# Summing the last chunk of a softmax's denominators on VectorE instead of TensorE, in a fused Perceiver block

## The chip, the core and the metric

The kernel runs on one core of a Trainium2 chip. A core has TensorE (matrix products, which it writes to the eight banks of PSUM), VectorE, ScalarE and GpSimd, and queues for transfers between HBM and SBUF; here SyncE (SP) and GpSimd issue them. The engines run side by side and wait for each other by semaphores only. The metric is the device time of one execution in microseconds, the median of several runs.

## What is computed

Three sublayers, each behind a layer norm and added to the input: a cross-attention of 256 queries (8 heads of 64) over 4416 keys (4096 of a context, 64 of a prompt, 256 of the input), a causal self-attention with 16 heads, and a mixture of experts (one base expert and eight routed ones). The change lies at the end of the first. Cut to that:

```python
def xattn(x, context, prompt, w_prompt, w_img, w_q, w_k, w_v, w_out, b_out):   # x is layer-normed
    q = x @ w_q
    ctx = concatenate([context, prompt @ w_prompt, x @ w_img])                 # 4096 + 64 + 256 rows
    k, v = ctx @ w_k, ctx @ w_v
    qh, kh, vh = split(q), split(k), split(v)                                  # 8 heads of 64
    attn = softmax(einsum('hid,hjd->hij', qh, kh) * 64 ** -0.5)
    out = einsum('hij,hjd->hid', attn, vh)
    return merge(out) @ w_out + b_out

x = x + xattn(layernorm(x), ...)
x = x + causal_attention(layernorm(x), ...)
x = x + experts(layernorm(x), ...)
```

## The kernel before, in words

The eight heads are worked off as four pairs (`PAIRS`); the two heads of a pair lie in the two halves of the 128 partitions. The keys are cut into 35 tiles of 128 (the last has 64 rows), nine chunks of four tiles (chunk 8 has the tiles 32, 33 and 34) and, per pair, `NU` = 18 units of two tiles; unit `u` = 18p + j counts them over all pairs. Scores are kept transposed, with keys on the partitions and the 256 queries of each head along the row. A unit goes through four engines:

- TensorE forms the scores (`scores`, L1315) in two banks, one per head.
- VectorE subtracts the queries' maxima from them and writes the result into one of five SBUF buffers, `ering[u % 5]` (`sub_unit`, L928).
- ScalarE takes the exponential there in place (`exp_unit`, L696), which counts up `e_ready`, once for each head.
- TensorE multiplies the values with it, into the bank `PV` that gathers a pair (`attend`, L1330).

The softmax's denominators are the sums of these exponentials over all keys. For pairs 0 to 2 GpSimd adds up every unit, elementwise, into `esum` or `esum_odd` (`esum[p % 2]`, 128 partitions by head, tile half and query, L564). `spread_den` then lets TensorE multiply that with a matrix of ones, which adds over the partitions and lays the sum on all 64 partitions of a head (L1356).

In the last pair (units 54 to 71) GpSimd doesn't do all of it. `PE_QUADS` (L69) names the chunks 2, 5 and 8, whose exponentials TensorE sums itself with a matrix of ones, right behind their value products in `attend_chunk` (L1343): the tile t goes to the 32 partitions of the column group t % 4 of the bank `DEN`, which gathers over the three chunks. `SUMMED` (L70) lists the units that are left to GpSimd; the last of them is unit 69. When the last chunk is in, VectorE copies `DEN` to SBUF (`den_copy`, L932 to L934), and `spread_den(PAIRS - 1)` (L1347) forms in `DEN`, anew, the ones product over `esum_odd` (its two tile halves, two heads, four products) and the product of the copy with `gsel`, which picks one row of each column group (L1359, two products). An fp32 product shows as two instructions in the trace.

Then `normalise_last` (L950) takes, for each half of the queries, the reciprocal of `DEN` (L956) and multiplies ScalarE's copy of `PV` (`sums_out`, L710) with it (L959). The out-projection (L1393) waits for that.

The order of each engine's instructions is written out by hand. In the last pair TensorE does, for each chunk g, the scores of units 2g and 2g + 1, then the value products of chunk g - 1; chunk 8's follow behind the loop, and `spread_den` behind them. VectorE does for each chunk the two subtractions and, for 3 to 6, a quarter of the reciprocals of the pair before (L941), with its product (L948) behind the last of them. GpSimd goes through its list, and behind it waits for the last value products, sets v2 and wc to zero or one (L567, L568), waits for the sums, clears nbx (L571, which lies on the buffers of `ering`) and issues the transfer of wc in four parts (L574). ScalarE, behind its last exponential, copies `PV`, loads a table and, once the sums are done, builds two masks over old buffers (L746) and takes the square roots of the next norm. SP waits for the last value products and then issues the weights of the first four experts.

Of the kernel before, what the change touches and what calls it, by code (L numbers as in the profile page):

```python
# [22 lines left out]
T, C = 256, 256  # L23
# [42 lines left out]
LOOK_ORDER = [(c, k) for c in (NCH - 1, *range(NCH - 1)) for k in range(4)]  # L66

NU = 2 * NCH
PE_QUADS = (2, 5, 8)  # L69
SUMMED = [p * NU + j for p in range(PAIRS) for j in range(NU) if p + 1 < PAIRS or j // 2 not in PE_QUADS]  # L70

DIRECT = {p * NU + 2 * g for p in (0, 2) for g in (1, 3, 5, 7)}
VG = [(_jt, min(_jt + 2, JT)) for _jt in range(0, JT, 2)]
# [18 lines left out]
def before(p, g):  # L92

    return (p, g - 1) if g else (p - 1, NCH - 1)
# [24 lines left out]
def perceiver(nc, x, ctxT, promptT, w_prompt, w_img, w_q, w_k, w_v, w_out, b_out, wdT, ups, w_c,  # L119
              gate_w, base_wgu, base_wd, exp_wgu, exp_wd, rope, out):  # L120
    with ExitStack() as stack:
        sem_of = {}

        def sem(name):
            sem_of[name] = stack.enter_context(nc.semaphore(name))
            return sem_of[name]
# [185 lines left out]
        st_done, mid_ready, e_ready, pv_done = sem("st_done"), sem("mid_ready"), sem("e_ready"), sem("pv_done")  # L312
        rden_ready = sem("rden_ready")
        summed = sem("summed")
        quad_done = sem("quad_done")
        den_out, pv_out, db_done, ot_ready = sem("den_out"), sem("pv_out"), sem("db_done"), sem("ot_ready")
        xo_done, xb_ready = sem("xo_done"), sem("xb_ready")
        kb_done, k2r_ready, k2_ready, q2r_ready = sem("kb_done"), sem("k2r_ready"), sem("k2_ready"), sem("q2r_ready")
# [80 lines left out]
        def head(h):  # L399
            return slice(64 * h, 64 * h + 64)  # L400
# [118 lines left out]
        @block.gpsimd  # L519
        def _(pool):  # L520
            pool.memset(ident[:], 0.0).then_inc(const_ready, 1)
            pool.memset(mask[:], 0.0).then_inc(const_ready, 1)
            pool.memset(ones[:], 1.0).then_inc(const_ready, 1)
            pool.memset(epst[:], EPS).then_inc(const_ready, 1)
            for e in range(E):
                pool.memset(iota8[:, e:e + 1], float(e)).then_inc(const_ready, 1)
            pool.wait_ge(const_ready, 4 + E)
            pool.affine_select(out=ident[:, :], in_=ident[:, :], compare_op=ALU.not_equal, fill=1.0, base=0,
                               pattern=[[-1, P]], channel_multiplier=1).then_inc(const_ready, 1)

            pool.affine_select(out=mask[:, P:2 * P], in_=mask[:, P:2 * P], compare_op=ALU.is_ge, fill=NEG, base=0,
                               pattern=[[-1, P]], channel_multiplier=1).then_inc(const_ready, 1)

            for c in range(NCH - 1):
                cols = slice(c * CHUNK, (c + 1) * CHUNK)
                pool.wait_ge(chi, 2 * c + 1)
                if c >= 2:
                    pool.wait_ge(crlo, c - 1)
                pool.tensor_tensor(c1l[:, cols], raw[:, c, 0, :], c1h[:, cols].bitcast(F32),
                                   ALU.subtract).then_inc(c1lo, 1)  # L540
                if c:
                    pool.wait_ge(chi, 2 * c + 2)
                    pool.wait_ge(c1lo, c + 1)
                    pool.tensor_tensor(cr[REST:P, cols], raw[0:REST, c, 1, :], cr[0:REST, cols].bitcast(F32),
                                       ALU.subtract).then_inc(crlo, 1)

            for n in SUMMED:
                p, j = divmod(n, NU)
                tiles, r = unit(j)
                part = slice(0, len(tiles))  # L550
                acc_e = esum[p % 2][0:r, :, part, :]
                if j == 0:
                    continue
                pool.wait_ge(e_ready, 2 * n + 2)
                if j == 1:
                    if p:
                        pool.wait_ge(summed, summed_to(n) - 2)
                    if p >= 2:
                        pool.wait_ge(db_done, p - 1)
                    pool.tensor_tensor(acc_e, ering[(n - 1) % RING][:, :, :, :], ering[n % RING][:, :, :, :],  # L560
                                       ALU.add).then_inc(summed, 2)
                else:
                    pool.wait_ge(summed, summed_to(n) - 1)
                    pool.tensor_tensor(acc_e, acc_e, ering[n % RING][0:r, :, part, :], ALU.add).then_inc(summed, 1)  # L564

            pool.wait_ge(pv_done, PAIRS * JT)
            pool.memset(v2[:, :, :, :], 1.0).then_inc(pad_ready, 1)  # L567
            pool.memset(wc[:, :, :], 0.0).then_inc(wc_zero, 1)  # L568
            pool.wait_ge(quad_done, len(PE_QUADS))
            pool.wait_ge(summed, len(SUMMED))  # L570
            pool.memset(nbx[:, :, :, :], 0.0).then_inc(pad_ready, 1)  # L571
            pool.wait_ge(wc_zero, 1)
            for r in range(4):
                pool.dma_start(wc[32 * r:32 * r + AD, :, :],  # L574
                               w_c.rearrange("(g r d) c -> r d g c", g=AG, r=4)[r]).then_inc(wc_in, 16)
            for k in range(3):
                pool.wait_ge(guh, k + 1)
                whole, part = gate_up_pieces(0, gu_l, gt_l)[k]
                pool.tensor_tensor(part, whole, gate_up_pieces(0, gu_h, gt_h)[k][1].bitcast(F32),
                                   ALU.subtract).then_inc(gul, 1)  # L580
# [5 lines left out]
        def _(act):  # L586
# [155 lines left out]
            act.wait_ge(pv_done, PAIRS * JT)  # L742
            act.wait_ge(summed, len(SUMMED))
            act.wait_ge(quad_done, len(PE_QUADS))
            for m, src in ((maskr, mask[:, P:2 * P]), (identr, ident[:, :])):
                act.activation(m[:, :, :], src.rearrange("p (a k) -> p a k", a=1).broadcast_to([P, 4, P]),  # L746
                               ACT.Copy).then_inc(mask_ready, 1)
# [68 lines left out]
        def _(dve):  # L816
# [115 lines left out]
            def den_copy():  # L932
                dve.wait_ge(quad_done, len(PE_QUADS))
                dve.tensor_copy(den[:, :], DEN[:, :]).then_inc(den_out, 1)  # L934

            def invert(p, part):

                if part == 0:
                    dve.wait_ge(den_kept, p + 1)
                q = slice(part * T // 4, (part + 1) * T // 4)  # L940
                ins = dve.reciprocal(rden[:, q], den[:, q])  # L941
                if part < 3:
                    ins.then_inc(rden_ready, 1)
                else:
                    link(ins)
                    dve.wait_ge(rden_ready, 3 * (p + 1))
                    dve.wait_ge(pv_out, p + 1)
                    dve.tensor_tensor(ot[:, p, :], pvs[:, :], rden[:, :], ALU.mult).then_inc(ot_ready, 1)  # L948
# [12 lines left out]
            for p in range(PAIRS):  # L961
                for g in range(NCH):
                    ahead, u = p + 1 < PAIRS, p * NU + 2 * g
                    if ahead:
                        keys_lo(p + 1, next_chunk(g))
                    if ahead and p and g == 0:
                        look_max(p + 1, next_chunk(g), 0)
                        look_max(p + 1, next_chunk(g), 1)
                    if u not in DIRECT:
                        sub_unit(u)  # L970
                    if ahead and not (p and g == 0):
                        look_max(p + 1, next_chunk(g), 0)
                        look_max(p + 1, next_chunk(g), 1)
                    if p and 3 <= g < 7:
                        invert(p - 1, g - 3)
                    if ahead:
                        look_max(p + 1, next_chunk(g), 2)
                        look_max(p + 1, next_chunk(g), 3)
                    sub_unit(u + 1)
                if p + 1 < PAIRS:  # L980
                    pair_max(p + 1)
            den_copy()
            normalise_last()


# [170 lines left out]
        def _(pe):  # L1156
# [39 lines left out]
            def bank_free(*what):  # L1196

                if free_when[what]:
                    pe.wait_ge(*free_when[what])
                return bank_at[what]  # L1200
# [146 lines left out]
            def spread_den(p):  # L1347

                pe.wait_ge(summed, summed_to(NU * (p + 1) - 1))
                last = p == PAIRS - 1  # L1350
                if last:
                    pe.wait_ge(den_out, 1)
                ps = DEN if last else bank_free("den", p)
                for t in range(2):
                    for h in range(2):
                        ins = mm(ps[head(h), 0:T], ones[:, 0:64], esum[p % 2][:, h, t, :], start=(t == 0), stop=(t == 1 and not last))  # L1356
                if last:
                    for h in range(2):
                        ins = mm(ps[head(h), 0:T], gsel[:, :], den[:, h * T:(h + 1) * T], start=False, stop=True)  # L1359
                ins.then_inc(db_done, 1)  # L1360

            for p in range(PAIRS):
                for g in range(NCH):
# [18 lines left out]
                        spread_den(p - 1)  # L1382
                    if g and not ahead:
                        attend_chunk(*before(p, g))
            attend_chunk(PAIRS - 1, NCH - 1)
            spread_den(PAIRS - 1)


            pe.wait_ge(wout_in, 16)
# [225 lines left out]
```

## Time and profile before

| | us |
|---|---|
| median of 3 runs | 435.96 |
| lowest and highest | 435.26, 436.57 |
| the profiled execution | 435.10 |
| its span, first to last instruction | 433.1 |
| TensorE busy | 413.1 |
| VectorE busy | 323.4 |
| ScalarE busy | 239.1 |
| GpSimd busy | 177.2 |

The page gives for each engine its busy time and share of the span. Its chain of waits goes back from the last instruction: at each step to what released it or, where it waited for nothing, to the instruction ahead of it on its engine; what stands in the chain is what set the time. The timeline lists the instructions of an engine in order of time and merges repeats. PE is TensorE, PEld its weight loads, DVE VectorE, ACT ScalarE, POOL GpSimd, SPq the queue of SyncE. L with a number is a line of the kernel.

### The profile page before, as it was taken

The page shows a single profiled execution, that of the slowest core. Times are in us where ns is not written, and L with a number is a line of the kernel's source. Part 1 is how long each engine was busy: PE and PEld are TensorE (multiplying, and loading weights), DVE is VectorE, ACT ScalarE, POOL GpSimd, SP SyncE. Part 2 cuts the span into 40 slices and gives each one's busy share as a digit, 9 for nine tenths or more (in the row PEclk, how much of TensorE's full clock was granted, in tenths as well). Part 3 has the DMA queues.
Part 4 walks back from the last instruction along what each step waited for, and adds up shares of the span by engine and source line. Part 5 has one row for each costly group of instructions (what it writes and reads, how often), then busy time and mean ns, then how long its engine had stood idle before and what let it go on. Part 6 is the DMA issues. An engine that isn't in the chain of part 4 may idle for free.

```text
span 433.1 us, 9025 instructions
## 1 busy us (share of the span) xinstructions
PE 413.1 (95%) x3573; PEld 334.9 (77%) x3573; DVE 323.4 (75%) x596; ACT 239.1 (55%) x451; POOL 177.2 (41%) x105
## 2 busy tenths in 40 slices
PE   3999999999999999999999899999899999999997
PEld 2788776666677787876676666477689999999997
DVE  4568647888976878758999667458359899998883
ACT  4566365555554455453455566524647867777651
POOL 2455103888846655727788678902300000000000
DMA  8990000000000000001000000499101645550000
GB/s 250 264 296 2 1 2 2 0 2 2 0 2 2 2 2 0 2 2 51 2 0 2 2 2 2 145 307 366 53 2 22 220 173 207 207 208 2 2 0 26
DMA packets 18921, 30.63 MB, mean 71 GB/s; under 512 B 2432, under 2 KB 14208, under 8 KB 18880
## 3 DMA queue, kind: packets, MB, share of 16 engines
q1 hardware_dynamic: 18752, 29.79, 21.4%
q8 instruction: 29, 0.48, 0.5%
q0 software_dynamic: 128, 0.26, 0.3%
q14 instruction: 12, 0.10, 0.1%
HBM read 29.79 MB, written 0.26 MB: 69 GB/s over the span
## 4 chain that ended last, share of the span: by engine, by line
PE 89%; DVE 5%; ACT 3%; issue 1%; DMA 1%; POOL 1%; DVEq 0%; POOLq 0%; ACTq 0%
PE bank L1330 14%; PE bank L1315 12%; PE bank L1224 11%; PE bank L1213 9%; PE bank L1544 6%; PE bank L1549 6%; PE bank L1545 5%; PE bank L1234 5%; PE bank L1567 3%; PE bank L1566 3%; PE bank L1569 2%; PE bank L1408 2%; PE bank L1180 1%; DVE ering L928 1%; DVE mx L881 1%
## 5 line engine op out<-in xcount | busy, mean ns | idle before, releaser
L881 DVE TENSOR_REDUCE mx<-bank 128x1 f32<-128x512 f32 (+1 forms) x144 | 87.6, 659 | 22.6 <-PE bank L1234 22.3
L928 DVE TENSOR_TENSOR ering<-bank,mb 128x512 f32<-128x512 f32 (+1 forms) x128 | 79.3, 664 | 23.9 <-PE bank L1315 19.2
L696 ACT ACTIVATE ering<-ering 128x512 f32<-128x512 f32 (+1 forms) x128 | 74.2, 614 | 26.3 <-DVE ering L928 26.2
L564 POOL TENSOR_TENSOR esum<-esum,ering 128x1024 f32<-128x1024 f32 (+1 forms) x32 | 74.4, 2324 | 15.4 <-ACT ering L696 12.9
L564 POOL TENSOR_TENSOR esum_odd<-esum_odd,ering 128x1024 f32<-128x1024 f32 (+1 forms) x26 | 61.0, 2346 | 28.0 <-ACT ering L696 26.6
L1330 PE MATMUL bank<-ering,v 128*64 128x256 f32 (+1 forms) x560 | 68.8, 386 | 2.0 <-ACT pvs L710 2.0
L1315 PE MATMUL bank<-qh,ks 64*128 64x256 f32 (+1 forms) x560 | 64.3, 289 | 0.9 <-DVE ering L928 0.8
L648 ACT ACTIVATE ks<-bank 128x512 fp32r<-128x512 f32 (+1 forms) x36 | 20.9, 580 | 75.3 <-PE bank L1224 75.3
L1330 PEld LDWEIGHTS bank<-ering,v 128*64 128x64 f32 (+1 forms) x560 | 37.2, 136 | 25.2 <-ACT ering L696 5.2
L1315 PEld LDWEIGHTS bank<-qh,ks 64*128 64x128 f32 (+1 forms) x560 | 48.0, 184 | 10.4 <-issue 7.9
L1544 PE MATMUL bank<-xh,gu_l 128*128 128x256 f32 x180 | 47.2, 284 | 0.0
L1545 PE MATMUL bank<-xh,gu_h 128*128 128x256 f32 x180 | 47.1, 283 | 0.0
L1315 PE MATMUL bank<-ql,ks 64*128 64x256 f32 x280 | 39.8, 278 | 0.0
L1549 PE MATMUL bank<-xl,gu_h 128*128 128x256 f32 x180 | 36.4, 283 | 0.0
L875 DVE TENSOR_TENSOR ks<-bank,ks 128x512 fp32r<-128x512 f32 (+1 forms) x36 | 23.9, 664 | 15.3 <-ACT ks L648 15.0
L1544 PEld LDWEIGHTS bank<-xh,gu_l 128*128 128x128 f32 x180 | 34.5, 192 | 0.1
L1545 PEld LDWEIGHTS bank<-xh,gu_h 128*128 128x128 f32 x180 | 34.5, 192 | 0.0
L789 ACT ACTIVATE hid_h<-hid 128x256 fp32r<-128x256 f32 (+1 forms) x54 | 22.3, 413 | 16.1 <-DVE hid L1096 11.1
L1234 PE MATMUL bank<-ks,qh 64*128 64x512 f32 (+1 forms) x144 | 30.6, 441 | 0.6 <-DVE ks L875 0.4
L1566 PE MATMUL bank<-wd_h,hid_h 128*128 128x256 f32 x108 | 30.1, 283 | 0.0
L1567 PE MATMUL bank<-wd_l,hid_h 128*128 128x256 f32 x108 | 30.1, 283 | 0.0
L1549 PEld LDWEIGHTS bank<-xl,gu_h 128*128 128x128 f32 x180 | 28.1, 192 | 0.1
(210 smaller groups left out, 880.4 us busy)
## 6 DMA issues: line engine op xcount, KB each, us to landing
wgu<-exp_wgu SPq DMA_DIRECT2D x8, 1408.0 KB, 6.7
wd<-exp_wd SPq DMA_DIRECT2D x8, 640.0 KB, 7.4
wdt_s<-wdT SPq DMA_DIRECT2D x3, 1024.0 KB, 9.6
raw<-ctxT SPq DMA_DIRECT2D x3, 512.0 KB, 7.4
wgu<-base_wgu SPq DMA_DIRECT2D x1, 1408.0 KB, 6.7
raw<-ctxT SPq DMA_DIRECT2D x5, 256.0 KB, 7.7
wd<-exp_wd SPq DMA_DIRECT2D x16, 64.0 KB, 7.1
wd<-base_wd SPq DMA_DIRECT2D x1, 640.0 KB, 9.0
```

Source lines behind the costliest of these rows:

```text
L564: pool.tensor_tensor(acc_e, acc_e, ering[n % RING][0:r, :, part, :], ALU.add).then_inc(summed, 1)
L696: act.activation(e, e, ACT.Exp, scale=XD ** -0.5).then_inc(e_ready, 1)
L881: dve.tensor_reduce(mx[:, k, c:c + 1], bank_at["look", p, c, k][:, 0:keys_of(c)], AX_X, ALU.max).then_inc(pr_max, 1)
L928: dve.tensor_tensor(ering[u % RING][0:r, h, 0:n, :], bank_at["scores", u, h][0:r, 0:n * T].rearrange("p (n t) -> p n t", n=n), top_of, ALU ...
L1224: ins = mm(ps[:, 0:w], s[:, cols], m[:, chunk], start=(t == 0), stop=(t == len(terms) - 1))
L1234: mm(to[h][:, 0:w], qh[head(h), p, qt * P:(qt + 1) * P], high[head(h)], start=True, stop=True).then_inc(pr_done, 1)
L1315: ins = mm(to[h][0:r, t * T:(t + 1) * T], k[head(h)], q[head(h), p, :], start=(i == 0 and u not in DIRECT), stop=(i == 2))
L1330: ins = mm(PV[64 * h:64 * h + 64, 0:T], v[0:r, jt, d0:d0 + XD], ering[u % RING][0:r, h, t, :], start=(jt == 0), stop=(jt == JT - 1))
L1544: mm(o, parts[ct][1], xh[:, ct, :], start=(ct == 0), stop=False)
L1545: mm(o, parts[ct][0], xh[:, ct, :], start=False, stop=False)
L1549: ins = mm(o, parts[ct][0], xl[:, ct, :], start=False, stop=(ct == CC - 1))
L1566: mm(o, hh, wh, start=(i == 0), stop=False)
```

## The change

TensorE sums only chunks 2 and 5 of the last pair. VectorE sums chunk 8: behind its last subtraction it adds the two tiles of unit 70 into a part of `esum[0]`, which is free by then, and adds unit 71's one tile (64 rows) to that (`sum_last`). With chunk 8 out of `DEN`, VectorE's copy of it moves ahead, to between the subtractions of units 68 and 69, and the product of the copy with `gsel` to ahead of the last value products (`spread_quads`). Behind these, `spread_last` adds the ones products over GpSimd's two halves, then waits for VectorE's sum and adds the two over that. GpSimd and ScalarE, which reuse the buffers, wait for that sum too.

```diff
-PE_QUADS = (2, 5, 8)
-SUMMED = [p * NU + j for p in range(PAIRS) for j in range(NU) if p + 1 < PAIRS or j // 2 not in PE_QUADS]
+PE_QUADS = (2, 5)
+SUMMED = [p * NU + j for p in range(PAIRS) for j in range(NU) if p + 1 < PAIRS or j // 2 not in (*PE_QUADS, NCH - 1)]
...
             pool.wait_ge(quad_done, len(PE_QUADS))
+            pool.wait_ge(last_sum, 1)
             pool.wait_ge(summed, len(SUMMED))
             pool.memset(nbx[:, :, :, :], 0.0).then_inc(pad_ready, 1)
...
             act.wait_ge(quad_done, len(PE_QUADS))
+            act.wait_ge(last_sum, 1)
...
+            def sum_last():
+                u = PAIRS * NU - 2
+                total = esum[0][:, :, 0, :]
+                dve.wait_ge(e_ready, 2 * u + 2)
+                link(dve.tensor_tensor(total, ering[u % RING][:, :, 0, :], ering[u % RING][:, :, 1, :], ALU.add))
+                r = rows_of(JT - 1)
+                dve.wait_ge(e_ready, 2 * u + 4)
+                dve.tensor_tensor(total[0:r], total[0:r], ering[(u + 1) % RING][0:r, :, 0, :], ALU.add).then_inc(last_sum, 1)
...
                     if p and 3 <= g < 7:
                         invert(p - 1, g - 3)
+                    if not ahead and g == 7:
+                        den_copy()
...
-            den_copy()
+            sum_last()
             normalise_last()
...
             def spread_den(p):
                 pe.wait_ge(summed, summed_to(NU * (p + 1) - 1))
-                last = p == PAIRS - 1
-                if last:
-                    pe.wait_ge(den_out, 1)
-                ps = DEN if last else bank_free("den", p)
+                ps = bank_free("den", p)
                 for t in range(2):
                     for h in range(2):
-                        ins = mm(ps[head(h), 0:T], ones[:, 0:64], esum[p % 2][:, h, t, :], start=(t == 0), stop=(t == 1 and not last))
-                if last:
+                        ins = mm(ps[head(h), 0:T], ones[:, 0:64], esum[p % 2][:, h, t, :], start=(t == 0), stop=(t == 1))
+                ins.then_inc(db_done, 1)
+
+            def spread_quads():
+                pe.wait_ge(den_out, 1)
+                for h in range(2):
+                    mm(DEN[head(h), 0:T], gsel[:, :], den[:, h * T:(h + 1) * T], start=True, stop=False)
+
+            def spread_last():
+                parts = (esum[1][:, :, 0, :], esum[1][:, :, 1, :], esum[0][:, :, 0, :])
+                pe.wait_ge(summed, len(SUMMED))
+                for t, part in enumerate(parts):
+                    if t == 2:
+                        pe.wait_ge(last_sum, 1)
                     for h in range(2):
-                        ins = mm(ps[head(h), 0:T], gsel[:, :], den[:, h * T:(h + 1) * T], start=False, stop=True)
+                        ins = mm(DEN[head(h), 0:T], ones[:, 0:64], part[:, h, :], start=False, stop=(t == 2))
                 ins.then_inc(db_done, 1)
...
+            spread_quads()
             attend_chunk(PAIRS - 1, NCH - 1)
-            spread_den(PAIRS - 1)
+            spread_last()
```

## Rows read from the trace of the kernel before

**Rows 1.** The page: busy time of each engine; the chain's shares by engine.

```profile
PE 413.1 (95%) x3573; PEld 334.9 (77%) x3573; DVE 323.4 (75%) x596; ACT 239.1 (55%) x451; POOL 177.2 (41%) x105
...
PE 89%; DVE 5%; ACT 3%; issue 1%; DMA 1%; POOL 1%; DVEq 0%; POOLq 0%; ACTq 0%
```

**Rows 2.** The chain in order of time, 255 to 300: start, us, what.

```profile
266.60 0.99 PE bank L1343 x8
...
272.35 3.42 PE bank L1330 x28
275.78 1.97 PE bank L1343 x6
277.75 0.02 issue
277.77 0.70 DVE den L934
278.47 0.14 issue
278.61 1.08 PE bank L1356 x8
279.69 0.43 PE bank L1359 x4
280.12 3.82 PE bank L1393 x16
```

**Rows 3.** Timeline, 264 to 300, a weight load: start, us, what, [idle before].

```profile
276.69 0.14 PEld L1343 LDWEIGHTS bank<-ering,ones 64*32 64x32 f32 x2 [0.84 <-issue]
```

**Rows 4.** Timeline of VectorE, 244 to 285.

```profile
265.92 0.43 DVE L948 TENSOR_TENSOR ot<-pvs,rden 128x256 f32<-128x256 f32 x1
...
268.64 2.48 DVE L928 TENSOR_TENSOR ering<-bank,mb 128x512 f32<-128x512 f32 x4 [1.09 <-POOL esum_odd L564]
272.11 1.94 DVE L928 TENSOR_TENSOR ering<-bank,mb 128x512 f32<-128x512 f32 x4 [0.98 <-PE bank L1315]
277.77 0.69 DVE L934 COPY den<-bank 128x512 f32<-128x512 f32 x1 [3.72 <-PE bank L1343]
280.16 0.96 DVE L956 RECIPROCAL rden<-bank 128x128 f32<-128x128 f32 x1 [1.70 <-PE bank L1359]
281.15 0.29 DVE L959 TENSOR_TENSOR ot<-pvs,rden 128x128 f32<-128x128 f32 x1
```

**Rows 5.** Timeline of ScalarE, 244 to 285.

```profile
269.36 2.42 ACT L696 ACTIVATE ering<-ering 128x512 f32<-128x512 f32 x4 [1.15 <-DVE ering L928]
272.83 1.84 ACT L696 ACTIVATE ering<-ering 128x512 f32<-128x512 f32 x4 [1.04 <-DVE ering L928]
...
283.69 0.29 ACT L590 ACTIVATE sd<-ag,epst 128x1 f32<-128x1 f32 x1 [4.69 <-DVE ag L832]
```

**Rows 6.** Timeline of GpSimd: 244 to 285; of 273.7 to 276, its last sum.

```profile
266.17 9.97 POOL L564 TENSOR_TENSOR esum_odd<-esum_odd,ering 128x1024 f32<-128x1024 f32 x4 [1.50 <-ACT ering L696]
...
273.79 2.35 POOL L564 TENSOR_TENSOR esum_odd<-esum_odd,ering 128x1024 f32<-128x1024 f32 x1
...
276.09 0.95 POOL L567 MEMSET v<- 128x1024 f32 x1
276.98 0.95 POOL L568 MEMSET wc<- 128x1024 f32 x1
277.87 0.95 POOL L571 MEMSET nbx<- 128x1024 f32 x1
278.77 2.17 POOL L574 DMA_DIRECT2D wc<-w_c  x4
```

**Rows 7.** Timeline of VectorE and of GpSimd, 160 to 172.

```profile
166.50 1.72 DVE L948 TENSOR_TENSOR ot<-pvs,rden 128x256 f32<-128x256 f32 x1
...
165.55 2.38 POOL L564 TENSOR_TENSOR esum_odd<-esum_odd,ering 128x1024 f32<-128x1024 f32 x1 [1.33 <-ACT ering L696]
```

**Rows 8.** VectorE's groups by form: line, what, count, busy us, mean ns, idle.

```profile
L1108 DVE TENSOR_TENSOR hid_l<-hid,hid_h 128x256 fp32r<-128x256 f32 x45 | 18.8, 417 | 0.3
...
L1111 DVE TENSOR_TENSOR hid_h<-hid,hid_h 64x256 fp32r<-64x256 f32 x9 | 3.8, 420 | 0.3
...
L849 DVE TENSOR_TENSOR wk1l<-wraw,wk1h 128x512 fp32r<-128x512 f32 x1 | 0.7, 692 | 1.8 <-ACT wk1h L609 1.8
```

**Rows 9.** SP's timeline; transfers, 275 to 282, us to landing; ScalarE's timeline.

```profile
277.19 1.64 SPq L513 DMA_DIRECT2D wd<-base_wd  x2
...
wd<-base_wd SPq DMA_DIRECT2D x2, 64.0 KB, 9.8
...
298.30 1.06 ACT L738 ACTIVATE gu_h<-wgu 128x1024 fp32r<-128x1024 f32 x1
```

**Rows 10.** Stretches: us, each engine's busy time, granted clock, DMA share, GB/s.

```profile
276.00:284.00 8.00, 7.12 (x37) 4.35 (x34) 4.08 (x9) 3.14 (x6) 4.93 (x8) 1.00 0.90 298
284.00:300.00 16.00, 15.41 (x90) 11.99 (x89) 9.87 (x21) 5.46 (x9) 0.56 (x1) 1.00 1.05 326
300.00:316.00 16.00, 14.11 (x245) 11.13 (x243) 9.32 (x17) 9.85 (x17) 5.97 (x3) 1.00 0.32 114
```

More of the change, by code:

```diff
@@ L314, in perceiver @@
         summed = sem("summed")
-        quad_done = sem("quad_done")
+        quad_done, last_sum = sem("quad_done"), sem("last_sum")
         den_out, pv_out, db_done, ot_ready = sem("den_out"), sem("pv_out"), sem("db_done"), sem("ot_ready")
```

## The prediction

> **What bounds the kernel now.** I began with the page's shares of busy time and its chain of waits: TensorE is busy for 413.1 of 433.1 us and carries 89% of the chain [rows 1]. So most of the span can be shortened only by taking TensorE work away, and the places where the chain leaves TensorE are few. Then I read the chain, in order of time, at the end of the first attention, where the changed lines lie [rows 2]. The reader is to see there that the last value products (L1330) end at 275.78, the three sums of the last chunk on TensorE (L1343, six instructions) take until 277.75, VectorE's copy of the bank (L934) until 278.47, and that TensorE starts the spreading sums (L1356, L1359) only at 278.61. These end at 280.12, and VectorE's reciprocal starts at 280.16 [rows 4]. The six instructions take 1.97 us, though eight of the same line took 0.99 us earlier [rows 2]: the four tiles of a full chunk go to four column groups and run beside each other, while the 64-row tile of the last chunk is loaded only at 276.69, after 0.84 us without a weight load [rows 3].
>
> Last I read the same stretch on the other engines. VectorE has nothing from 274.05 (272.11 + 1.94) to 277.77 [rows 4]. ScalarE has finished the exponentials of unit 70 at about 274.05 (two instructions from 272.83; four of the kind took 2.42, so 0.61 each) and those of unit 71 at 274.67 (272.83 + 1.84) [rows 5]. GpSimd works off a backlog: four sums without a gap from 266.17 to 276.14, the last of them for unit 69, then memsets [rows 6].
>
> **The change part by part.**
>
> *Removed from the path:* the six instructions of chunk 8 (1.97 us), and the wait for the copy behind them: 0.02 + 0.70 + 0.14 = 0.86 us [rows 2].
>
> *The copy, moved* (0.69 us [rows 4]) to between VectorE's subtractions of units 68 and 69. Its wait is for chunk 5's sums on TensorE, which end at 267.59 in the chain (266.60 + 0.99) [rows 2], while the subtractions of 68 begin at 268.64, so it waits for nothing. Queued behind it are the subtractions of unit 69: they end at 271.12 + 0.69 = 271.81, and ScalarE has unit 69 at about 272.5 instead of 271.78 [rows 4, 5]. TensorE wants it when it is through unit 68, half a chunk (0.94 us) behind 272.35, at 273.3 [rows 2]. The subtractions of unit 70 wait for TensorE until 272.11 in any case [rows 4]. Cost nothing, with 0.3 us left on VectorE; without that cover it would be 0.69 us at most.
>
> *The spreading of the copied sums* (L1359, 0.43 us [rows 2]) moves ahead of chunk 8's value products. TensorE works there without a gap: 28 instructions in 3.42 us. So it is not hidden, and the value products end at 275.78 + 0.43 = 276.21. It goes from one place of the path to another: zero in the sum. What starts with those products shifts by 0.43 us: the weight transfers on SP, GpSimd's memsets, ScalarE's copy of the products. The first expert weights are used at 298.30, and their last transfer, issued by 278.83 (277.19 + 1.64) and landing in 9.8 us, is there at 288.6 [rows 9]: 9.7 us of cover.
>
> *TensorE's own path after the change:* 276.21, then the four products over the two running sums (1.08 us), then two over VectorE's sum (0.43 us, as L1359, same shape): 277.72. GpSimd's sum ends at 276.14 and so costs nothing there. Against 280.12 that is 2.40 us less.
>
> *VectorE's two additions* are what could come later. One without hindrance takes 0.69 us for 512 elements with both inputs in SBUF, and the number of partitions does not matter (0.417 us at 128 and 0.420 at 64) [rows 8]. The first can start at about 274.1. But GpSimd started its last sum at 273.79 [rows 6], and the trace has the same meeting once: the product of L948, two SBUF inputs, was issued at 166.50 while GpSimd's sum ran from 165.55 to 167.93, and took 1.72 us, until 168.22; the one that met no GpSimd instruction took 0.43 [rows 4, 7]. It ended 0.29 us after GpSimd's, so it had the port from 0.14 us ahead of that end. Here that gives 276.14 - 0.14 = 276.00. First addition until 276.69, a chained start 0.04 us later, second until 277.42, and 0.14 us to TensorE (as L934 to L1356): 277.56. The last two products end at 277.99, after which the reciprocal starts at 278.03 instead of 280.16: **2.13 us less**. VectorE, not TensorE, is late, by 0.27 us.
>
> *Bounds of what the trace doesn't show.* The second addition would run beside GpSimd's memset of v2 (about 276.3 to 277.25). If a memset held the port like a sum, it would start at 277.25 and cost 0.5 us. VectorE's bank copy at 277.77 had memsets beside it and took its usual 0.69 us, so I take zero. The Trainium skill (SBUF — State Buffer, "Who interferes with whom") says that a VectorE instruction with two SBUF inputs contends with a GpSimd instruction that reads SBUF, not with one that only writes; by it these 0.5 us are zero too, which no row here shows for two inputs. The products of L959 (0.29 us each, two SBUF inputs) will now fall beside GpSimd's four transfers of wc (0.54 us each [rows 6]), which had just ended before: 0 to 0.54 us each, zero taken, since what these issue is descriptors and not a sum over SBUF. The other end: no blocking at all, when TensorE's path decides, 2.40 us.
>
> *The added waits.* TensorE's wait for the copy, ahead of the last value products, is met at 270.6. Behind GpSimd's wait for VectorE's sum stand the memset of nbx and the transfers of wc, behind ScalarE's the two masks and the roots of the norm; ScalarE then idled 4.69 us before those roots [rows 5]. Nothing on the path.
>
> *Sum and what follows it.* The whole chain from the reciprocal on hangs together: the out-projection, the norms and the second attention, with TensorE at granted clock 1.00 [rows 10], and no engine there waits for something that has a time of its own. So the shift carries to the end: span 433.1 - 2.1 = 431.0, and the profiled execution 435.1 - 2.1 = 433.0. That execution is 0.9 under the median of 435.96 (435.26 to 436.57), so for a median I expect 435.96 - 2.1 = **433.8 us**, 0.5% faster. About 0.3% (1.3 us) is what can be told from no change.
>
> **The rivals.**
>
> *No port lock here* (VectorE slips its first addition in front of GpSimd's last sum, or isn't held): TensorE's path decides, 2.4 us, 433.6. For it: VectorE would need to arrive before 273.65, only 0.4 us ahead of 274.05. Against it: exactly that arrival, and the 1.72 us of L948. If it did slip in, GpSimd's sum would end 0.7 us later and return some 0.5 of it.
>
> *GpSimd's writes hold the port too:* the second addition waits for a memset (0.5) and both products of L959 for a transfer (1.1): 2.1 - 1.6 = 0.5 us, 435.4, no change that can be told. For it: these stand next to each other for the first time. Against it: the untouched bank copy.
>
> *VectorE loses every arbitration (the slower side).* The place is the port at 276.0: if GpSimd's two memsets, ready at 276.3, went ahead of the first addition, it would start at 278.1 (276.3 + 2 x 0.9), the second end at 279.5, and the spreading at 280.1: as before, nothing gained. GpSimd's third memset and its transfers, which now wait for VectorE, would run from 279.5 to 282.6 (0.9 + 2.17), and L959, due at 281.15, would be held until 282.6: 1.5 us slower, 437.4. It decides from the point where the addition gets its port later than 276.6 (the 2.1 us less the 1.5 of L959 leave 0.6 behind 276.0). Against it: in the one case of the trace VectorE got the port at the very end of GpSimd's instruction. The memsets aren't even released until the value products end.
>
> *Given back later:* something between 280 and 320 turns out to have a time of its own (weights, wc, the masks). Then up to 2.1 us would be lost, 435.9. Against it the 9.7 us of cover and the chain without a DMA there.
>
> **How the numbers follow.** Forecast (2.1) 0.62; no lock (2.4) 0.12; writes hold the port (0.5) 0.11; given back 0.07; every arbitration lost 0.08, which also takes in what I don't see. Faster by over 0.3%: the first two and a third of the partial cases, 0.77; same 0.15; slower 0.08. The range: its low end is the gain of 2.4 us with the half us that the median may lie under this one's (its three runs lie 0.7 below to 0.6 above), 433.0; its high end is the case of held writes, 435.4. This leaves out most of what is given back or slower, some 0.15.
>
> **What would show it.** Right: VectorE's first addition begins near 274.1 and lasts about 2.6 us, to the end of GpSimd's last sum; the second takes 0.69; the chain runs through both into the last two products; the reciprocal starts near 278.0. Wrong: a first addition of 0.7 us (no lock), a second or a product of L959 well over their 0.69 and 0.29 (writes hold the port), a subtraction of unit 70 later than 272.1 (the moved copy isn't hidden), or a stretch from the reciprocal to the first expert longer than before.

## The result and the profile after

The changed kernel took 433.3 us (median of 8 runs, 432.75 to 434.07), the kernel before 435.2 us (8 runs, 434.78 to 436.57): a ratio of 0.9952, with 0.9939 to 0.9964 as its 95% interval. The forecast was 433.8 us, 0.5% faster, with 433.0 to 435.4 as its range.

The profiled execution after took 433.84 us, its span is 431.8. That is only 1.3 us under the span of before, because this execution reached the end of the first attention later: the first load of x arrived 0.39 us later (VectorE's first statistics start at 3.91 instead of 3.52), and by the first product of the last chunk's scores the lag was 0.79. The change isn't the reason: a second profile of the changed kernel starts those scores at 270.79. So below I compare one stretch, inside of a profile: from TensorE's first scores of the last chunk to VectorE's reciprocal (280.16 before [rows 4]). Its start before, from TensorE's timeline of that kernel (start, us, engine, line):

```profile
271.02 0.39 PE L1315 MATMUL bank<-qh,ks 64*128 64x256 f32 x2
```

That makes 9.14 us before. After, TensorE's timeline from 264 to 284 (L1329 are the scores, L1373 the gsel products, L1344 the value products, L1382 the ones products):

```profile
271.81 0.39 PE L1329 MATMUL bank<-qh,ks 64*128 64x256 f32 x2
...
274.85 0.60 PE L1373 MATMUL bank<-den,gsel 128*64 128x256 f32 x4
275.28 1.61 PE L1344 MATMUL bank<-ering,v 128*64 128x256 f32 x12
276.99 1.08 PE L1382 MATMUL bank<-esum_odd,ones 128*64 128x256 f32 x8
278.26 0.65 PE L1382 MATMUL bank<-esum,ones 128*64 128x256 f32 x4 [0.19 <-DVE esum L946]
```

VectorE's timeline of the same kernel, which answers to [rows 4]:

```profile
270.63 0.68 DVE L936 COPY den<-bank 128x512 f32<-128x512 f32 x1
...
272.89 1.94 DVE L930 TENSOR_TENSOR ering<-bank,mb 128x512 f32<-128x512 f32 x4 [0.39 <-PE bank L1329]
274.88 2.62 DVE L943 TENSOR_TENSOR esum<-ering 128x512 f32<-128x512 f32 x1
277.52 0.68 DVE L946 TENSOR_TENSOR esum<-esum,ering 64x512 f32<-64x512 f32 x1
278.96 0.96 DVE L968 RECIPROCAL rden<-bank 128x128 f32<-128x128 f32 x1 [0.76 <-PE bank L1382]
279.95 0.29 DVE L971 TENSOR_TENSOR ot<-pvs,rden 128x128 f32<-128x128 f32 x1
```

and GpSimd's, which answers to [rows 6]:

```profile
266.95 9.99 POOL L564 TENSOR_TENSOR esum_odd<-esum_odd,ering 128x1024 f32<-128x1024 f32 x4 [1.50 <-ACT ering L697]
276.96 0.95 POOL L567 MEMSET v<- 128x1024 f32 x1
...
279.64 2.17 POOL L575 DMA_DIRECT2D wc<-w_c  x4
```

The stretch is now 278.96 - 271.81 = 7.15 us, 1.99 less. From the reciprocal to the end of the span it is 152.84 us (431.8 - 278.96), against 152.94 before: what was gained there is kept. The chain in order of time runs through both additions and no longer through a copy. It follows semaphores, so all of the 2.63 us of the first addition stands there as VectorE's:

```profile
274.88 2.63 DVE esum L943
277.50 0.02 issue
277.52 0.69 DVE esum L946
278.22 0.04 issue
278.26 0.65 PE bank L1382 x4
278.92 3.83 PE bank L1417 x16
```

The reader is to see three things. The first addition lasts 2.62 us, until 0.56 us behind the end of GpSimd's last sum (276.94). The second, beside GpSimd's memset, takes its plain 0.68. And TensorE stands still for 0.19 us ahead of its last two products, which then take 0.65 us. The 0.43 us that the chain of before has for two such products [rows 2] is only the part behind the end of those ahead of them; in TensorE's timeline of before the same four instructions last 0.63, of which 0.20 lie beside the products ahead (until 279.69):

```profile
279.49 0.63 PE L1359 MATMUL bank<-den,gsel 128*64 128x256 f32 x4
```

### The profile page after: what moved, and what is told of

Its sections match the earlier page's. It is cut to its first block, busy times and chain, and to the rows that moved or that the text cites. A ratio compares the mean times of both kernels' runs of the same rounds, so it can differ in the third digit from the quotient of the medians.

```text
span 431.8 us, 9024 instructions
## 1 busy us (share of the span) xinstructions
PE 412.1 (95%) x3571; PEld 335.1 (78%) x3571; DVE 326.5 (76%) x598; ACT 239.1 (55%) x451; POOL 177.3 (41%) x105
## 4 chain that ended last, share of the span: by engine, by line
PE 88%; DVE 6%; ACT 3%; issue 1%; DMA 1%; POOL 1%; DVEq 0%; POOLq 0%; ACTq 0%
PE bank L1344 13%; PE bank L1329 12%; PE bank L1238 11%; PE bank L1227 9%; PE bank L1568 6%; PE bank L1573 6%; PE bank L1569 6%; PE bank L1248 5%; PE bank L1591 3%; PE bank L1590 3%; PE bank L1593 3%; PE bank L1432 2%; PE bank L1194 1%; DVE ering L930 1%; DVE mx L883 1%
## 5 line engine op out<-in xcount | busy, mean ns | idle before, releaser
L1344 PE MATMUL bank<-ering,v 128*64 128x256 f32 (+1 forms) x560 | 68.8, 386 | 2.0 <-ACT pvs L711 2.0
L1329 PE MATMUL bank<-qh,ks 64*128 64x256 f32 (+1 forms) x560 | 64.3, 289 | 0.9 <-DVE ering L930 0.8
L1344 PEld LDWEIGHTS bank<-ering,v 128*64 128x64 f32 (+1 forms) x560 | 37.3, 136 | 25.0 <-issue 5.1
L1329 PEld LDWEIGHTS bank<-qh,ks 64*128 64x128 f32 (+1 forms) x560 | 48.2, 184 | 10.4 <-issue 7.9
L1329 PE MATMUL bank<-ql,ks 64*128 64x256 f32 x280 | 39.8, 278 | 0.0
L1573 PE MATMUL bank<-xl,gu_h 128*128 128x256 f32 x180 | 36.4, 283 | 0.0
```

The lines of the kernel that those rows point to most:

```text
L1329: ins = mm(to[h][0:r, t * T:(t + 1) * T], k[head(h)], q[head(h), p, :], start=(i == 0 and u not in DIRECT), stop=(i == 2))
L1344: ins = mm(PV[64 * h:64 * h + 64, 0:T], v[0:r, jt, d0:d0 + XD], ering[u % RING][0:r, h, t, :], start=(jt == 0), stop=(jt == JT - 1))
L1573: ins = mm(o, parts[ct][0], xl[:, ct, :], start=False, stop=(ct == CC - 1))
```

## The experiments

Each run is compared with the kernel before by its time and with the changed kernel by two stretches of its profile: the one named above, and the experts, from the start of TensorE's first product with the split weights to the start of its last down product. The stretches repeat to 0.01 us, the times don't: in the profiles the first scores of the last chunk started anywhere from 270.71 to 272.10, which is the scatter of the start of the kernel. Medians that are 0.5 us apart are therefore not told apart, stretches are.

| kernel | stretch, us | experts, us | ratio to before (95%) |
|---|---|---|---|
| before | 9.14 | 108.96 | |
| changed | 7.15 | 108.95 | 0.9952 (0.9939 to 0.9964) |
| changed, again | 7.15 | 108.96 | 0.9957 (0.9942 to 0.9972) |
| unit 69 left out on GpSimd | 6.57 | 108.96 | 0.9949 (0.9935 to 0.9962) |
| GpSimd's last sum second | 7.69 | 108.96 | 0.9961 (0.9947 to 0.9974) |
| nothing spread ahead | 7.15 | 108.96 | 0.9956 (0.9941 to 0.9971) |
| copy twice | 7.15 | 108.96 | 0.9944 (0.9931 to 0.9957) |
| before, last sum over 128 rows | 8.19 | 108.16 | 0.9955 (0.9941 to 0.9968) |
| before, shifted by 128 bytes | 9.14 | 108.15 | 0.9979 (0.9967 to 0.9991) |
| before, shifted behind the ring | 9.13 | 108.96 | one run |
| before, shifted by 64 bytes | 9.13 | 107.71 | one run |
| half of unit 69 on VectorE | 6.80 | 108.95 | 0.9936 (0.9921 to 0.9950) |
| the same, shifted by 128 bytes | 6.80 | 108.15 | 0.9936 (0.9918 to 0.9954) |
| the same, shifted by 64 bytes | 6.86 | 107.44 | 0.9929 (0.9916 to 0.9943) |

**The changed kernel again**, for its place beside the others.

> The changed kernel once more, beside the others on one chip: about 1.9 us under the kernel before. VectorE's first addition again ends some 0.6 us behind the end of GpSimd's last sum, and TensorE idles about 0.2 us for the second.

It came out so: 433.21 us, the first addition 2.61 us, the same stretch to 0.01.

**Is it the port?** GpSimd leaves the sum of unit 69 out.

```diff
             for n in SUMMED:
...
+                if n == SUMMED[-1]:
+                    pool.wait_ge(summed, summed_to(n) - 1)
+                    pool.memset(gone[:, :], 0.0).then_inc(summed, 1)
+                    continue
```

> The changed kernel, where GpSimd leaves the sum of unit 69 out (a one-element memset in its place), so that these keys miss in the denominators. Theory (the port): GpSimd is done before VectorE's first addition is issued, so this takes 0.69 us instead of 2.6, the second ends some 1.9 us earlier, TensorE's own path sets the end, and the time is 0.2 to 0.4 us less than the changed kernel's. Rival (the addition is slow by itself, by its strided rows): it takes 2.6 us again and the time stays.

VectorE's timeline of that kernel, and then TensorE's:

```profile
274.19 0.69 DVE L948 TENSOR_TENSOR esum<-ering 128x512 f32<-128x512 f32 x1
274.91 0.68 DVE L951 TENSOR_TENSOR esum<-esum,ering 64x512 f32<-64x512 f32 x1
277.69 0.96 DVE L973 RECIPROCAL rden<-bank 128x128 f32<-128x128 f32 x1 [2.10 <-PE bank L1387]
```

```profile
274.59 1.61 PE L1349 MATMUL bank<-ering,v 128*64 128x256 f32 x12
276.13 1.08 PE L1387 MATMUL bank<-esum_odd,ones 128*64 128x256 f32 x8
277.04 0.60 PE L1387 MATMUL bank<-esum,ones 128*64 128x256 f32 x4
```

With the same operands and the same strides the addition takes 0.69 us. So the 1.93 us more of the changed kernel are a wait for GpSimd. No semaphore stands for it, so the sentence that the engines wait for each other by semaphores only has this exception. The stretch is shorter by 0.58 us, more than the 0.2 to 0.4 expected, and TensorE's rows say where: its ones products start 1.54 us behind the first of the last value products, in the changed kernel 1.71 (276.99 - 275.28), so GpSimd's late end itself cost 0.17; from their start to the last products it is 0.91 us instead of 1.27, which is 0.36 of waiting for VectorE; the last 0.05 are behind that.

**Who is first?** GpSimd's last sum waits for the last exponential, and so comes behind VectorE's first addition.

```diff
-                pool.wait_ge(e_ready, 2 * n + 2)
+                pool.wait_ge(e_ready, 2 * n + 2 if n != SUMMED[-1] else 2 * PAIRS * NU)
```

> The changed kernel, but GpSimd's last sum (unit 69) waits for the last exponential, so that VectorE's first addition is issued ahead of it. Theory (who is issued first holds the port to its end): the first addition takes 0.69 us, GpSimd's sum begins behind it and takes 2.4 us, the second addition is held by it or holds it; from the first scores of the last chunk to the reciprocal 0.7 to 1.1 us more than in the changed kernel. Rival (VectorE's two-input instructions always yield to GpSimd's): the first addition is held again and lasts over 2 us.

VectorE's timeline of that kernel, and then GpSimd's:

```profile
274.41 0.69 DVE L943 TENSOR_TENSOR esum<-ering 128x512 f32<-128x512 f32 x1
275.13 2.82 DVE L946 TENSOR_TENSOR esum<-esum,ering 64x512 f32<-64x512 f32 x1
```

```profile
275.06 2.35 POOL L564 TENSOR_TENSOR esum_odd<-esum_odd,ering 128x1024 f32<-128x1024 f32 x1 [1.10 <-ACT ering L697]
```

Now the first addition is free, as GpSimd's sum starts only 0.04 us ahead of its end, and the second is held: issued 0.07 us behind GpSimd's start, it ends at 277.95, which is GpSimd's end (277.41) less 0.14 plus 0.68. The arithmetic that the prediction took from one meeting of L948 holds to 0.01 us at another place. The stretch grew by 0.54 us, less than the 0.7 to 1.1 expected, as TensorE then ran its last six products without a stop.

In this meeting GpSimd was first again, so the run alone doesn't refute the rival that VectorE always yields. A place that the change doesn't touch does. In the kernel before, a product of L948 is issued 0.03 us ahead of one of GpSimd's sums (VectorE's timeline, then GpSimd's):

```profile
226.68 0.42 DVE L948 TENSOR_TENSOR ot<-pvs,rden 128x256 f32<-128x256 f32 x1
```

```profile
226.71 2.65 POOL L564 TENSOR_TENSOR esum<-esum,ering 128x1024 f32<-128x1024 f32 x1
```

The product takes its plain 0.42, and GpSimd's sum 2.65 us, where every other sum of that shape takes 2.35 to 2.43; in the changed kernel it is 0.42 and 2.64. So VectorE doesn't yield by rule: who was issued first went through, and the other waited. The Trainium skill (SBUF — State Buffer, "Who interferes with whom") says the same: the shared ports are an exclusive lock, and issue order decides who blocks. The trace agrees on both, and on the memset, which only writes: beside it the second addition took 0.68 us in the changed kernel.

**Does the spreading ahead pay?** The copy and the gsel products go back to the end; only the sum of chunk 8 stays on VectorE.

```diff
-            spread_quads()
             attend_chunk(PAIRS - 1, NCH - 1)
+            spread_quads()
             spread_last()
...
-                    if not ahead and g == 7:
-                        den_copy()
...
+            den_copy()
             sum_last()
```

> The changed kernel, but VectorE's copy of DEN goes back behind its last subtraction and the two gsel products go back behind the last value products; chunk 8 is still summed on VectorE. Theory: the gsel products lie on TensorE's path at either place, and the copy fits in while VectorE waits for the port, so the time is the changed kernel's within 0.15 us. Rival (spreading ahead is a part of the gain): 0.4 to 0.6 us slower than the changed kernel.

The stretch is 7.15 us, to 0.01 that of the changed kernel. (The median of 433.83 us lies 0.6 over the changed kernel's second one, but the runs of both spread from 432.7 to 434.2.) VectorE's timeline shows why the copy costs nothing there either:

```profile
274.97 0.67 DVE L936 COPY den<-bank 128x512 f32<-128x512 f32 x1
275.57 2.12 DVE L943 TENSOR_TENSOR esum<-ering 128x512 f32<-128x512 f32 x1
```

It eats into the wait for the port, and the addition ends where it would have. So the second half of the change gave nothing by itself; all of the gain is the sum that left TensorE, and with it the copy's wait.

**How much cover has the moved copy?** A second copy into a spare tile stands behind the first.

```diff
                         den_copy()
+                        dve.tensor_copy(den2[:, :], DEN[:, :])
```

> The changed kernel with a second copy of DEN, into a spare tile, behind the moved one. Theory: VectorE had 0.4 us left there, so the subtractions of unit 70 come about 0.2 us later; TensorE is still busy with chunk 7 and the first addition still waits for GpSimd's sum, so the stretch from the first scores of the last chunk to the reciprocal stays 7.08 us within 0.1. Rival (the moved copy has used up the cover): 0.3 to 0.6 us more.

Again 7.15 us, the changed kernel's own (the 7.08 of the expectation was not its value). VectorE's subtractions of units 69 to 71 now run without a gap, and the first addition is issued later but ends at the same place:

```profile
272.09 3.13 DVE L931 TENSOR_TENSOR ering<-bank,mb 128x512 f32<-128x512 f32 x6
275.26 2.49 DVE L944 TENSOR_TENSOR esum<-ering 128x512 f32<-128x512 f32 x1
```

277.75 - 272.08 = 5.67 us behind the first scores; in the changed kernel 277.50 - 271.81 = 5.69.

**What did the 64-row tile cost before?** In the kernel before, the last tile is summed over all 128 rows, with a matrix of ones above and zeros below.

```diff
-                        ins = mm(DEN[32 * g:32 * g + 32, :], ones[0:r, 0:32], ering[(p * NU + t // 2) % RING][0:r, :, t % 2, :],
+                        w = ones[:, 0:32] if r == P else top64[:, :]
+                        ins = mm(DEN[32 * g:32 * g + 32, :], w, ering[(p * NU + t // 2) % RING][:, :, t % 2, :],
```

> The kernel before, but TensorE's sum of the last tile (64 rows) is taken over 128 rows, with a matrix that has ones in the upper 64 rows and zeros below, so that the three sums of chunk 8 have one shape. Theory (a product over 64 rows doesn't start beside those over 128 rows in another column group): the six instructions take 1.0 to 1.1 us instead of 1.97, and the kernel is 0.9 us faster than before, about half of what the change brought. Rival (the 0.84 us ahead of the last two come from something else, as the wait for the buffer or the end of the value products): they take 1.97 us again and the time stays.

In the chain of that kernel the six instructions take 1.02 us, and the copy follows:

```profile
276.71 1.02 PE bank L1347 x6
...
277.75 0.70 DVE den L937
```

The stretch is 8.19 us, 0.95 less, as the theory had it. The run with the shift alone (below) keeps 9.14, so the 0.95 come from the shape and not from the shift. So the unequal shape, and not the sum as such, was half of what the change removed: 0.95 of 1.99 us. But the kernel was 2.0 us faster in time (433.87 against 435.86 us), not 0.9. The profile puts 0.80 us of that into the experts, 108.16 instead of 108.96, which this edit doesn't touch; the last 0.2 are less than the medians tell apart. Its new tile of 128 bytes a partition, though, moves all tiles behind it.

**Is it the place of the buffers?** An unused tile in the kernel before, ahead of the ring (`gsel` lies just before it):

```diff
         gsel = at("gsel", [P, XD], F32)
+        pad = at("pad", [P, 32], F32)
```

> The kernel before, with nothing but an unused tile of 128 bytes a partition at the place of the upper-half matrix of the run over 128 rows, so that all tiles behind it lie 128 bytes higher. The experts, from the first product with the split weights to the last, took 108.95 to 108.96 us in every profile of this study but in that run (108.16). Theory (where the buffers lie sets the pace of those products): they take 108.2 here too, and the kernel is 0.8 us faster than before, the stretch from the first scores of the last chunk to the reciprocal staying 9.14. Rival (something else in that run): 108.95 and no change.

> The kernel before with the unused 128 bytes behind the ring of buffers instead of ahead of it, so that the experts' xh, xl, hid and acc, which lie over the ring, stay where they were. If the place of those (TensorE reads xh and xl in every gate product) set the pace, the experts take 108.95 us again; if it was a tile behind the ring, 108.15. The stretch from the first scores of the last chunk to the reciprocal stays 9.14 in either case.

> The kernel before with an unused tile of 64 bytes ahead of the ring. If any place but the old one helps, the experts take about 108.15 us; if it needs the 128 bytes, 108.95. (The 2048 bytes of the run with the second copy left them at 108.96.)

The 128 bytes alone bring 108.15 us in the experts, 9.14 in the stretch and 0.9979 of the time. Behind the ring they bring nothing: 108.96. With 64 bytes (`[P, 16]`) TensorE's timeline shows the first and the last product at

```profile
320.83 0.36 PE L1545 MATMUL bank<-xh,gu_l 128*128 128x256 f32 x1
...
428.54 0.28 PE L1568 MATMUL bank<-wd_l,hid_h 128*128 128x256 f32 x1
```

107.71 us, 1.25 less than before, more than the 108.15 expected. The 2048 bytes of the second copy's spare tile left 108.96.

**Can VectorE be relieved?** GpSimd adds only the first tile of unit 69, VectorE the second.

```diff
-                part = slice(0, len(tiles))
+                part = slice(0, len(tiles) if n != SUMMED[-1] else 1)
...
+                link(dve.tensor_tensor(total, total, ering[(u - 1) % RING][:, :, 1, :], ALU.add))
                 r = rows_of(JT - 1)
```

> The changed kernel, where GpSimd adds only the first tile of unit 69 and VectorE adds the second to its own sum. Theory: GpSimd ends 1.1 to 1.2 us sooner, VectorE's three additions start that much sooner and end some 0.4 us sooner than the two did, so TensorE's path sets the end: 0.2 to 0.4 us less than the changed kernel. Rival (the third addition costs what the port gives back): the same time within 0.1, or up to 0.7 us more if an addition is held again.

GpSimd's timeline of that kernel, and then VectorE's:

```profile
266.97 8.90 POOL L564 TENSOR_TENSOR esum_odd<-esum_odd,ering 128x1024 f32<-128x1024 f32 x4 [1.50 <-ACT ering L697]
```

```profile
274.89 1.53 DVE L943 TENSOR_TENSOR esum<-ering 128x512 f32<-128x512 f32 x1
276.45 0.69 DVE L944 TENSOR_TENSOR esum<-esum,ering 128x512 f32<-128x512 f32 x1
277.18 0.68 DVE L947 TENSOR_TENSOR esum<-esum,ering 64x512 f32<-64x512 f32 x1
```

GpSimd ends 1.07 us sooner, the first addition with it, and three additions end (277.86) sooner than two did. The stretch is 6.80 us, 0.35 less than the changed kernel's. With the shifts:

> The changed kernel with the second tile of unit 69 on VectorE, and with the same unused 128 bytes. If the shift is what helped the experts, they take 108.2 us, and with the 2.3 us of the shorter stretch the kernel is about 3.1 us faster than before. Rival: 108.95 us and 2.3 to 2.6 us faster.

> The changed kernel with the second tile of unit 69 on VectorE and the unused 64 bytes ahead of the ring: stretch from the first scores of the last chunk to the reciprocal 6.80, experts 107.7, so 2.3 + 1.25 = 3.6 us faster than before and 1.6 us faster than the changed kernel. Rival (the two don't add, as the shift also touches the ring's buffers in the stretch): 2.3 to 3.1 us faster than before.

The two add in the profiles: 6.80 and 108.15, which are 3.15 us less than before, and 6.86 and 107.44, 3.80 less. In time the first was at 432.55 us against 435.73, so 3.2 less, but its ratio of 0.9936 has 2.8 us as its middle and is that of the run without a shift; the second at 432.36 against 435.07, 2.7 less where 3.6 was expected; its ratio of 0.9929 has 3.1 us as its middle and 3.6 inside of its interval. It has the lowest median of the study, though the medians don't separate it from the one without a shift.

## Why the prediction was right, and where it missed

*The place and the mechanism.* The chain lost what it was said to lose, the six instructions and the copy's wait, and the gain was kept to the end (152.84 against 152.94 us). The forecast of 433.8 us lies 0.5 over the measured 433.3. Two errors that partly cancel make this up: the median of 435.96 then known came down by 0.76 to 435.2, and the gain was 1.9 in the medians of eight (1.99 in the stretch) instead of 2.13. That the time came out so close is in part luck; the gain is what was forecast well. Its chances don't quite add up: with a third of the two partial cases (0.18), faster comes to 0.80 and the same to 0.12, not 0.77 and 0.15.

*The moved copy.* Right: it ran at 270.63 without a wait, unit 70's subtractions started at 272.89, 1.08 us behind the first scores as before (272.11 - 271.02 = 1.09), and a second copy cost nothing.

*The gsel products are on the path at either place.* Right, shown by the run with nothing ahead.

*The port.* Right: with the lag of 0.79 us the first addition was expected until 277.48 and ended at 277.50, the second until 278.21 and ended at 278.20. The run without unit 69 and the one with GpSimd second show that it is this wait, and the sum of 2.65 us at 226.71 that the order of issue makes it. The rival without a lock falls.

*The writes beside the additions.* Zero was taken and zero was measured: 0.68 us beside the memset, 0.29 beside the transfers of wc. The rivals of the held writes and of every lost arbitration fall.

*What missed.* The step "the last two products end at 277.99" was a term mis-sized. It took 0.43 us for them, which is what they add behind products that they overlap; behind a stop there is nothing to overlap, and they took their whole 0.65. The hand-over from VectorE took 0.06 us instead of 0.14. Together 0.14 us: 1.99 instead of 2.13. And "GpSimd's sum ends at 276.14 and so costs nothing there" was wrong by 0.17 us, as the run without unit 69 shows; that didn't change the sum, since VectorE was later still. TensorE's own path was worth 2.57 us (9.14 - 6.57), not 2.40, by overlaps too: in the run without unit 69 the stretch of the last value products is 3.82 us (272.38 to 276.20) with the gsel products in it, against 3.49 without them, so these add 0.33 and not 0.43, and the ones products start 0.07 us ahead of its end.

*What the prediction didn't see.* It read the late weight load of the 64-row tile rightly but didn't price it: 0.95 us could have been had in the kernel before by giving that product 128 rows.

## What to carry to other kernels

Before VectorE gets an addition of two SBUF tensors, look at what GpSimd is doing at that very moment: if its sum was issued first, the addition ends at GpSimd's end less 0.14 us plus its own time in every meeting here, however early it was issued (0.48 us later changed nothing in the run with nothing ahead), and shortening GpSimd's last instruction (here by 1.07 us) is worth more than an earlier issue. A chain of semaphores doesn't show such a wait; an instruction that lasts longer than its like does. When a sum leaves TensorE, ask first whether its shape was the cost: three products of one shape took 1.02 us, with one of 64 rows among them 1.97. And compare stretches inside of profiles when the start of a kernel scatters by as much as the gain.

## What the runs showed of the hardware that was not expected

The address of buffers sets the pace of a part of the experts' products: moving the tiles over the ring (xh, xl, hid, acc and the like) by 64 bytes took 108.96 us to 107.71 (107.44 with half of unit 69 on VectorE), by 128 bytes to 108.15, by 2048 not at all, and moving only what lies behind the ring not at all. The products' number, shapes and granted clock (1.00) are the same. The groups of the profile's page say which products: those that multiply xh or xl, the expert's input, by gu take less (so do those of xl, 36.4 and then 35.8 us), and the down products over hid_h, which lies ahead of the ring and doesn't move, take the same. First the kernel before, then the one with 64 bytes:

```profile
L1545 PE MATMUL bank<-xh,gu_h 128*128 128x256 f32 x180 | 47.1, 283 | 0.0
...
L1566 PE MATMUL bank<-wd_h,hid_h 128*128 128x256 f32 x108 | 30.1, 283 | 0.0
```

```profile
L1546 PE MATMUL bank<-xh,gu_h 128*128 128x256 f32 x180 | 46.4, 279 | 0.0
...
L1567 PE MATMUL bank<-wd_h,hid_h 128*128 128x256 f32 x108 | 30.1, 283 | 0.0
```

So the pace changed only in products that read xh or xl. Whether it is their own address or that of another tile over the ring which is in use beside them, and what in the address counts, was not tried and stays open.
